# Two edge scatters of a graph-network kernel, issued with 128 lanes in place of 125

## The chip, the core and the metric

One Trainium2 chip, one of its cores. The metric is the device time of one execution in microseconds (us), the median of three runs. The core's engines are TensorE (PE; its weight loads are PEld), VectorE (DVE), ScalarE (ACT), GpSimd (POOL) and SyncE (SP); DMAs are issued by SP, ACT and POOL and carried by 16 DMA engines.

## What is computed

Four pre-normalised residual layers on a graph of 3125 nodes with 256 features and 50000 edges, all on the same edges `src`, `dst` (`dst` is sorted; the attention groups by `src`, the other layers by `dst`):

```
x = x + attention(relu(layernorm(x)), W, a_l, a_r, row=src, col=dst)   # 4 heads, softmax over the edges of a row
x = x + two_graph_convolutions(relu(layernorm(x)), src, dst, edge_weight)
x = x + edge_conditioned_conv(relu(layernorm(x)), src, dst, edge_attr_64)   # batch norm, residual
x = x + mesh_network(relu(layernorm(x)), edge_attr_3, src, dst)   # 3 steps of an edge and a node network
```

Each layer gathers a row of a table for every edge, makes a message of it, and sums the messages into the rows of the other endpoint.

## The kernel before

**Lists.** A segment sum is done as a product with a one-hot matrix: the edges are put into lists sorted by the tile of 125 nodes that they sum into (25 tiles), padded so that each unit of 256 edges (G = 2 blocks of 128) touches one tile. There are UNITS = 220 units, BLOCKS = 440 blocks, so a list has 56320 slots. The kernel makes two such lists itself, one by `src` and one by `dst`. The raw edges lie with P = 125 partitions of EC = 400 edges each; DVE computes every edge's slot (`find_places`), and the edge's data then has to go there.

**The scatter by `src`** moves one number per edge (4 B, `value`) into the DRAM list `by_src`. It is split: for KP = 224 of the 400 columns DVE builds one-hot rows (L1113, L1114, L1116, the hot loop) and PE sums them; the other 176 columns are 176 indirect DMAs of POOL (L648), each of which takes one column, one number in each of 125 partitions, to 125 slots. SP then loads the list (`lists_in["src"]`), DVE combines both parts into the gather indices SIDX (L1151 to L1157), and POOL starts the gathers of the maxima stage (`gather("max")`, L683).

**The scatter by `dst`** moves a record of REC = 72 numbers (288 B: a header of 8 and the 64 edge attributes). `scatter_records` (L653 to L662) is 400 indirect DMAs in 50 groups of CH = 8; a group's records lie in one of two slots, which SP fills by `load_records` (L545 to L550: one DMA for the attributes at L546, one for the headers at L549) once the scatters that last used that slot have landed (`scattered`). When all have landed, SP loads the headers back in two parts (`lists_in["dst"]`, 64 and 376 blocks, 32 B from each slot) into DH. POOL runs the whole scatter after the maxima stage, beside the attention stage, which needs no gathers: its rows were spilled to DRAM and ACT reloads them (`gat<-spill`, L842).

**Behind it.** DVE clears ACC (L1147), turns the first part into indices DIDX (`take_list(0)`, L1372, as `lists_ready["dst"]`), and POOL starts the gathers of the first convolution (`gather("l1a")`, L683: 440 indirect DMAs of 128 rows of 1 KB into a ring of RING = 4 units). In that pass each unit also has its one-hots turned by PE for later layers, and SP stores them (`store_turned`, L574, `turned_of<-msg`); DVE rewrites a slot of `stage` (L1397) only when the store made four units before has landed (`pre_stored`). The second part of the list is taken at unit LATE = 24.

All 3080 gathers on POOL have 128 partitions; the 576 scatters have 125.

Of the kernel before, what the change touches and what calls it, by code (L numbers as in the profile page):

```python
# [16 lines left out]
F32 = mybir.dt.float32  # L17
I32 = mybir.dt.int32
# [7 lines left out]
P = 125  # L26
# [10 lines left out]
BLOCKS = UNITS * G  # L37
EC = E // P
HW = 8
EA = 64  # L40
AK = 96
REC = HW + EA
CH = 8
# [87 lines left out]
def build(nc, x, src, dst, edge_attr_3, edge_attr_64, edge_weight, L0_gnn_W, L0_gnn_a_l, L0_gnn_a_r,  # L131
# [4 lines left out]

    by_dst = nc.dram_tensor("by_dst", (128 * BLOCKS, REC), F32, kind="Internal").ap()
    by_src = nc.dram_tensor("by_src", (128 * BLOCKS, 1), F32, kind="Internal").ap()
    rows_h = nc.dram_tensor("rows_h", (N + 128, AW), F32, kind="Internal").ap()
# [7 lines left out]
    with ExitStack() as ctx:  # L147
# [111 lines left out]
        place_of = {"dst": BT[0:P, 10 * EC:11 * EC].bitcast(I32), "src": BT[0:P, 11 * EC:12 * EC].bitcast(I32)}  # L259
        record = BT[0:P, 12 * EC:12 * EC + 2 * CH * REC].rearrange("p (s j c) -> p s j c", s=2, c=REC)  # L260
        AT = 12 * EC + 2 * CH * REC
# [19 lines left out]
        pad_out = sem("pad_out")  # L281
        slots_blank = sem("slots_blank")
        placed = sem("placed")
        attr_landed = [sem(f"attr_landed{r}") for r in range(2)]
# [226 lines left out]
        def _(sp):  # L511
# [24 lines left out]
            def spill_unit(v, r, on):  # L536
                sp.wait_ge(landed[r], (laps(v, r, RING) + 1) * 16 * G)
                sp.dma_start(spill[bass.ds(v * 128, 128), :], gat[:, r, :, :].rearrange("p g c -> p (g c)")
                             ).then_inc(spilled[r], 16)
                if isinstance(v, int) and v == EARLY - 1:  # L540
                    sp.wait_ge(placed, 2)
                    for k in range(2):
                        load_records(k, k)
# [79 lines left out]
        def _(pool):  # L623
            pool.iota(IOTA[:, :], pattern=[[1, UNITS]], base=0, channel_multiplier=0,
                      allow_small_or_imprecise_dtypes=True).then_inc(consts, 1)
            pool.iota(LOC, pattern=[[0, BLOCKS]], base=0, channel_multiplier=1,
                      allow_small_or_imprecise_dtypes=True).then_inc(slots_blank, 1)
            pool.iota(IOTAH[:, :], pattern=[[1, BLOCKS]], base=0, channel_multiplier=0,
                      allow_small_or_imprecise_dtypes=True).then_inc(consts, 1)
# [14 lines left out]

            pool.wait_ge(placed, 1)
            pool.wait_ge(pairs_blank, 16)
            for k in range(KP, EC):
                pool.indirect_dma_start(  # L648
                    by_src, bass.IndirectOffsetOnAxis(ap=place_of["src"][:, k:k + 1], axis=0),
                    value[:, k:k + 1], None).then_inc(pairs_out[(k - KP) // CH % 2], 16)  # L650

            def scatter_records():
                pool.wait_ge(placed, 2)  # L653
                pool.wait_ge(blank_out, 16 * (BLOCKS // 22))
                for v in range(EC // CH):
                    r = v % 2
                    pool.wait_ge(attr_landed[r], (v // 2 + 1) * 32)
                    for j in range(CH):
                        k = v * CH + j
                        pool.indirect_dma_start(  # L660
                            by_dst, bass.IndirectOffsetOnAxis(ap=place_of["dst"][:, k:k + 1], axis=0),
                            record[:, r, j, :], None).then_inc(scattered[r], 16)  # L662

# [235 lines left out]
        def _(dve):  # L899
# [10 lines left out]
            dve.memset(flat[:, 0:22 * REC].rearrange("p (j c) -> p j c", c=REC)[:, :, 0], -1.0).then_inc(blanked, 1)  # L910
            dve.wait_ge(slots_blank, 1)
            dve.tensor_copy(flat[:, 0:22 * REC].rearrange("p (j c) -> p j c", c=REC)[:, :, 1], LOC[:, 0:22]).then_inc(blanked, 1)

# [946 lines left out]
```

## Time and profile before

| | us |
| --- | --- |
| median of 3 runs (5854.11 to 5860.99) | 5859.37 |
| the profiled execution, its own time | 5857.11 |
| its span, first to last instruction | 5855.3 |
| POOL busy | 3641.4 |
| DVE busy | 4078.1 |
| PE busy | 4122.9 |
| ACT busy | 2311.1 |

The profile is of one execution. An engine's busy time is a union of its instructions; the sequencer's work (branches, semaphores, the issue of a DMA by SP or ACT) does not count as busy, but an indirect DMA of POOL does, since POOL computes its descriptors. The stages in order of time: scatter by `src` and first projection to 383 us, maxima to 965, attention to 1560, first convolution to 2250, second to 2920, edge-conditioned layer to 3540, then three mesh steps.

### The profile page before, as it was taken

The page shows a single profiled execution, that of the slowest core. Times are in us where ns is not written, and L with a number is a line of the kernel's source. Part 1 is how long each engine was busy: PE and PEld are TensorE (multiplying, and loading weights), DVE is VectorE, ACT ScalarE, POOL GpSimd, SP SyncE. Part 2 cuts the span into 40 slices and gives each one's busy share as a digit, 9 for nine tenths or more (in the row PEclk, how much of TensorE's full clock was granted, in tenths as well). Part 3 has the DMA queues.
Part 4 walks back from the last instruction along what each step waited for, and adds up shares of the span by engine and source line. Part 5 has one row for each costly group of instructions (what it writes and reads, how often), then busy time and mean ns, then how long its engine had stood idle before and what let it go on. Part 6 is the DMA issues. An engine that isn't in the chain of part 4 may idle for free.

```text
span 5855.3 us, 103850 instructions
## 1 busy us (share of the span) xinstructions
PE 4122.9 (70%) x20572; PEld 2856.3 (49%) x20573; DVE 4078.1 (70%) x13207; ACT 2311.1 (39%) x6796; POOL 3641.4 (62%) x3671
## 2 busy tenths in 40 slices
PE   4767666888556666777577776777777777777774
PEld 2226555665445543444344455555555555555552
DVE  8998876777755555333756557777777777777776
ACT  1039887873322221000111111455525555255552
POOL 3757767887667764777177750677607776077760
PEclk6786656778878887666699998999999999999997
DMA  6127666666476553333145531566506665066650
GB/s 207 20 78 213 204 190 173 151 148 166 111 161 184 182 175 91 105 105 105 43 129 131 131 99 31 158 183 181 163 28 178 183 180 162 23 186 181 181 150 22
DMA packets 631016, 803.23 MB, mean 137 GB/s; under 512 B 314180, under 2 KB 469303, under 8 KB 630868
## 3 DMA queue, kind: packets, MB, share of 16 engines
q0 software_dynamic: 172672, 419.96, 26.1%
q1 hardware_dynamic: 393404, 294.58, 17.2%
q10 hardware_dynamic: 64792, 87.10, 5.3%
q8 instruction: 46, 0.75, 0.1%
q14 instruction: 102, 0.84, 0.0%
HBM read 638.15 MB, written 160.91 MB: 136 GB/s over the span
## 4 chain that ended last, share of the span: by engine, by line
DVE 29%; issue 22%; POOL 16%; PE 10%; DMA 10%; DVEq 7%; ACT 5%; ACTq 0%; SPq 0%; POOLq 0%
POOL gat L683 16%; DVE msg L1553 6%; DMA gat<-rows,DIDX 6%; DVE small L1545 5%; PE ps L1682 4%; DVEq L364 4%; PE ps L1628 3%; ACT small L890 3%; DVE wide L1232 2%; DMA gat<-rows_h,SIDX 2%; DVE KEEP L1116 1%; ACT msg L803 1%; DVE KEEP L1114 1%; PE ps L1726 1%; DVE KEEP L1113 1%
## 5 line engine op out<-in xcount | busy, mean ns | idle before, releaser
L683 POOL DMA_INDIRECT gat<-rows,DIDX x2640 | 2512.4, 952 | 1583.6 <-issue 717.0
L1143 DVE TENSOR_TENSOR ACC<-ps,ACC 125x256 f32 (+2 forms) x1540 | 636.3, 413 | 836.7 <-PE ps L1682 581.6
L1682 PE MATMUL ps<-msg,ohw 128*125 128x258 f32 (+1 forms) x3520 | 1008.9, 412 | 9.4 <-ACT ohw L880 8.5
L1682 PE MATMUL ps<-gat,oh 128*125 128x256 f32 x1760 | 706.5, 541 | 386.8 <-DMA gat<-rows,DIDX 261.3
L1682 PEld LDWEIGHTS ps<-gat,oh 128*125 128x125 f32 x1760 | 414.6, 261 | 606.5 <-issue 321.9
L1682 PEld LDWEIGHTS ps<-msg,ohw 128*125 128x125 f32 x3520 | 640.2, 202 | 92.8 <-ACT ohw L880 12.5
L1817 PE MATMUL ps<-BT,DH 125*128 x1320 | 368.1, 279 | 416.6 <-DVE msg L1553 277.9
L803 ACT ACTIVATE msg<-oh,gat 128x125 f32<-128x125 f32 x1760 | 522.2, 385 | 240.5 <-DMA gat<-rows_h,SIDX 193.9
L880 ACT ACTIVATE ohw<-DH,small 128x125 f32<-128x125 bf16 x1320 | 454.6, 392 | 339.0 <-DVE small L1540 334.3
L660 POOL DMA_INDIRECT by_dst<-BT x400 | 497.0, 1243 | 127.4 <-issue 119.5
L886 ACT ACTIVATE msg<-msg 128x512 f32<-128x512 f32 x660 | 415.7, 630 | 396.0 <-DVE msg L1553 396.0
L683 POOL DMA_INDIRECT gat<-rows_h,SIDX x440 | 417.2, 948 | 197.1 <-issue 107.0
L1702 PE MATMUL ps<-IDENT,msg 128*125 128x128 f32 x1760 | 399.4, 398 | 191.1 <-ACT msg L803 119.7
L1545 DVE BATCH_NORM_STATS2 small<-msg 128x6 f32<-128x256 f32 x1320 | 494.2, 416 | 2.1 <-ACT msg L886 2.1
L1817 PEld LDWEIGHTS ps<-BT,DH 125*128 125x128 bf16 x1320 | 129.5, 98 | 686.9 <-issue 678.4
L1702 PEld LDWEIGHTS ps<-IDENT,msg 128*125 128x125 f32 x1760 | 343.6, 291 | 246.9 <-ACT msg L803 177.5
L1553 DVE TENSOR_TENSOR msg<-ps,gat 128x512 f32<-128x512 f32 x660 | 445.0, 674 | 13.5 <-PE ps L1820 8.6
L1131 DVE TENSOR_SCALAR oh<-IOTA,DH 128x125 f32<-128x125 f32 x1320 | 379.1, 347 | 0.0
L1818 PE MATMUL ps<-BT,DH 125*128 x1320 | 366.2, 277 | 0.0
L1820 PE MATMUL ps<-SH,DH 96*128 96x256 bf16 x1320 | 364.0, 276 | 0.0
L1819 PE MATMUL ps<-KEEP,DH 125*128 x1320 | 361.4, 274 | 0.0
L1682 PE MATMUL ps<-msg,oh 128*125 128x256 f32 x880 | 246.4, 403 | 147.0 <-issue 74.7
(287 smaller groups left out, 6921.4 us busy)
## 6 DMA issues: line engine op xcount, KB each, us to landing
DH<-turned_of SPq DMA_DIRECT2D x660, 192.0 KB, 2.5
spill<-gat SPq DMA_DIRECT2D x220, 260.0 KB, 3.0
gat<-spill ACTq DMA_DIRECT2D x220, 260.0 KB
gat<-rows,DIDX POOLq DMA_INDIRECT x2640
turned_of<-msg SPq DMA_DIRECT2D x220, 192.0 KB, 2.3
by_dst<-msg SPq DMA_DIRECT2D x20, 792.0 KB, 17.2
ohT<-by_dst SPq DMA_DIRECT2D x220, 64.0 KB, 2.2
BT<-in_edge_attr SPq DMA_DIRECT2D x50, 250.0 KB
```

The lines of the kernel that those rows point to most:

```text
L660: pool.indirect_dma_start(by_dst, bass.IndirectOffsetOnAxis(ap=place_of["dst"][:, k:k + 1], axis=0), record[:, r, j, :], None).then_inc(sc ...
L683: pool.indirect_dma_start(gat[:, r, g, 0:width], None, table, bass.IndirectOffsetOnAxis(ap=index[:, v * G + g:v * G + g + 1], axis=0)).the ...
L803: ins = act.activation(cand[:, r % 2, h, g, :], oh[:, r, g, 0:P], ACT.Identity, bias=gat[:, r, g, D + h:D + h + 1], scale=-BIG)
L880: ins = act.activation(ohw[:, o % 2, g, :], tring[:, k, g * 128:g * 128 + P], ACT.Copy, scale=small[:, 8 + o * 2 + g:9 + o * 2 + g])
L886: act.activation(msg[:, o, :, 0:D], msg[:, o, :, 0:D], ACT.Relu).then_inc(msg_relu, 1)
L1131: ins = dve.tensor_scalar(dest[:, r, g, 0:P], (IOTAB if dest is ohb else IOTA)[:, 0:P], head_[:, bass.ds(col, 1)], None if scale is None e ...
L1143: dve.tensor_tensor(A[:, bass.ds(t * aw, width)], psum[6 + r % 2][0:P, 0:width], A[:, bass.ds(t * aw, width)], ALU.add).then_inc(acc_done, 1)
L1545: ins = dve.bn_stats(small[:, 16 + g * 6:22 + g * 6], msg[:, o, g, 0:D])
L1553: dve.tensor_tensor(msg[:, o, :, 0:D], psum[2 + o % 2][:, :].rearrange("p (g f) -> p g f", g=G), gat[:, o, :, 0:D], ALU.add).then_inc(msgs, 1)
L1682: ins = pe.matmul(psum[6 + r % 2][0:P, 0:width], lhs(g), rhs(g), start=(g == 0), stop=(g == G - 1))
L1702: ins = pe.transpose(psum[2 + 2 * (r % 2) + h // 2][0:P, (h % 2) * 256 + g * 128:(h % 2) * 256 + g * 128 + 128], cand[:, r % 2, h, g, :], ...
L1817: pe.matmul(place, own_T, BTB[0:P, bass.ds(t * 2 * D, D)], start=True, stop=False)
```

## The change

The two DRAM lists get SPARE = 3 x 400 = 1200 more slots behind the 56320. The tiles that hold indices, values and records (all in BT) are named over all 128 partitions (`lanes_of`, `lanes_value`, `lanes_record`). POOL first sets partitions 96 to 127 of values and records to zero, and fills the indices by an iota whose lanes 125, 126 and 127 point at spare slots, each at its own; DVE overwrites lanes 0 to 124 with the real ones. A new semaphore `lanes_blank` orders this ahead of DVE's use of BT, of the scatters and of SP's first record load. All 176 + 400 scatters are then issued on 128 partitions. Record loads stay at 125 partitions. Nothing else changes.

```diff
--- before.py
+++ after.py
@@ -36,6 +36,7 @@
 UNITS = -(-MOST // RING) * RING
 BLOCKS = UNITS * G
 EC = E // P
+SPARE = (128 - P) * EC
 HW = 8
 EA = 64
 AK = 96
@@ -134,8 +135,9 @@
           L3_gnn_oe, L3_gnn_W2e, L3_gnn_b2e, L3_gnn_W1n, L3_gnn_b1n, L3_gnn_gn, L3_gnn_on, L3_gnn_W2n,
           L3_gnn_b2n, out):
-    by_dst = nc.dram_tensor("by_dst", (128 * BLOCKS, REC), F32, kind="Internal").ap()
-    by_src = nc.dram_tensor("by_src", (128 * BLOCKS, 1), F32, kind="Internal").ap()
+    to_dst = nc.dram_tensor("by_dst", (128 * BLOCKS + SPARE, REC), F32, kind="Internal").ap()
+    to_src = nc.dram_tensor("by_src", (128 * BLOCKS + SPARE, 1), F32, kind="Internal").ap()
+    by_dst, by_src = to_dst[0:128 * BLOCKS, :], to_src[0:128 * BLOCKS, :]
     rows_h = nc.dram_tensor("rows_h", (N + 128, AW), F32, kind="Internal").ap()
     spill = nc.dram_tensor("spill", (128 * UNITS, G * AW), F32, kind="Internal").ap()
     rows = nc.dram_tensor("rows", (N, D), F32, kind="Internal").ap()
@@ -257,7 +259,10 @@
         LOC = SH[:, 0:BLOCKS]
         list_i = DH[:, 0:BLOCKS].bitcast(I32)
         place_of = {"dst": BT[0:P, 10 * EC:11 * EC].bitcast(I32), "src": BT[0:P, 11 * EC:12 * EC].bitcast(I32)}
-        record = BT[0:P, 12 * EC:12 * EC + 2 * CH * REC].rearrange("p (s j c) -> p s j c", s=2, c=REC)
+        lanes_value = BT[:, HW * EC:(HW + 1) * EC]
+        lanes_of = {"dst": BT[:, 10 * EC:11 * EC].bitcast(I32), "src": BT[:, 11 * EC:12 * EC].bitcast(I32)}
+        lanes_record = BT[:, 12 * EC:12 * EC + 2 * CH * REC].rearrange("p (s j c) -> p s j c", s=2, c=REC)
+        record = lanes_record[0:P]
         AT = 12 * EC + 2 * CH * REC
         count = sb("count", [P, T])
         units_i = BT[:, AT + T:AT + 2 * T].bitcast(I32)
@@ -280,6 +285,7 @@
         pairs_blank = sem("pairs_blank")
         pad_out = sem("pad_out")
         slots_blank = sem("slots_blank")
+        lanes_blank = sem("lanes_blank")
         placed = sem("placed")
         attr_landed = [sem(f"attr_landed{r}") for r in range(2)]
         scattered = [sem(f"scattered{r}") for r in range(2)]
@@ -539,6 +545,7 @@
                              ).then_inc(spilled[r], 16)
                 if isinstance(v, int) and v == EARLY - 1:
                     sp.wait_ge(placed, 2)
+                    sp.wait_ge(lanes_blank, 4)
                     for k in range(2):
                         load_records(k, k)
@@ -625,6 +632,14 @@
                       allow_small_or_imprecise_dtypes=True).then_inc(consts, 1)
             pool.iota(LOC, pattern=[[0, BLOCKS]], base=0, channel_multiplier=1,
                       allow_small_or_imprecise_dtypes=True).then_inc(slots_blank, 1)
+            pool.wait_ge(slots_blank, 1)
+            pool.memset(lanes_value[96:128, :], 0.0).then_inc(lanes_blank, 1)
+            pool.wait_ge(lanes_blank, 1)
+            pool.memset(lanes_record[96:128], 0.0).then_inc(lanes_blank, 1)
+            pool.wait_ge(lanes_blank, 2)
+            for name in ("src", "dst"):
+                pool.iota(lanes_of[name], pattern=[[1, EC]], base=128 * BLOCKS - P * EC, channel_multiplier=EC
+                          ).then_inc(lanes_blank, 1)
             pool.iota(IOTAH[:, :], pattern=[[1, BLOCKS]], base=0, channel_multiplier=0,
                       allow_small_or_imprecise_dtypes=True).then_inc(consts, 1)
             pool.iota(IOTAB[:, :], pattern=[[1, 128]], base=0, channel_multiplier=0,
@@ -643,11 +658,12 @@
                                pattern=[[1, 128]], channel_multiplier=-1).then_inc(consts, 1)
             pool.wait_ge(placed, 1)
+            pool.wait_ge(lanes_blank, 4)
             pool.wait_ge(pairs_blank, 16)
             for k in range(KP, EC):
                 pool.indirect_dma_start(
-                    by_src, bass.IndirectOffsetOnAxis(ap=place_of["src"][:, k:k + 1], axis=0),
-                    value[:, k:k + 1], None).then_inc(pairs_out[(k - KP) // CH % 2], 16)
+                    to_src, bass.IndirectOffsetOnAxis(ap=lanes_of["src"][:, k:k + 1], axis=0),
+                    lanes_value[:, k:k + 1], None).then_inc(pairs_out[(k - KP) // CH % 2], 16)
             def scatter_records():
                 pool.wait_ge(placed, 2)
@@ -658,8 +674,8 @@
                     for j in range(CH):
                         k = v * CH + j
                         pool.indirect_dma_start(
-                            by_dst, bass.IndirectOffsetOnAxis(ap=place_of["dst"][:, k:k + 1], axis=0),
-                            record[:, r, j, :], None).then_inc(scattered[r], 16)
+                            to_dst, bass.IndirectOffsetOnAxis(ap=lanes_of["dst"][:, k:k + 1], axis=0),
+                            lanes_record[:, r, j, :], None).then_inc(scattered[r], 16)
             def gather(name, table, width, index):
@@ -909,6 +925,7 @@
             dve.wait_ge(blanked, 4)
             dve.memset(flat[:, 0:22 * REC].rearrange("p (j c) -> p j c", c=REC)[:, :, 0], -1.0).then_inc(blanked, 1)
             dve.wait_ge(slots_blank, 1)
+            dve.wait_ge(lanes_blank, 4)
             dve.tensor_copy(flat[:, 0:22 * REC].rearrange("p (j c) -> p j c", c=REC)[:, :, 1], LOC[:, 0:22]).then_inc(blanked, 1)
```

POOL at the program's start, before (SH, ACC and IOTAB are constant tables):

```order
L626 IOTA SH 128x440
L628 IOTA ACC 125x440
L630 IOTA IOTAB 128x128
L632 MEMSET ONES 128x128
L633 MEMSET IDENT 128x128
```

and with the change:

```order
L633 IOTA SH 128x440
L636 MEMSET BT 32x400
L638 MEMSET BT 32x1152
L641 IOTA BT 128x400 x2
L643 IOTA ACC 125x440
L645 IOTA IOTAB 128x128
L647 MEMSET ONES 128x128
```

Two memsets and two iotas on BT stand between the second and the third constant.

POOL's indirect DMAs, before (the last row closes the program):

```order
L648 DMA by_src<-BT 56320x1 x176
L683 DMA gat<-rows_h,SIDX 128x260 x440
L660 DMA by_dst<-BT 56320x72 x400
L683 DMA gat<-rows,DIDX 128x256 x2640
L147 UNCONDITIONAL_BRANCH
```

and with the change:

```order
L664 DMA by_src<-BT 57520x1 x176
L699 DMA gat<-rows_h,SIDX 128x260 x440
L676 DMA by_dst<-BT 57520x72 x400
L699 DMA gat<-rows,DIDX 128x256 x2640
L149 UNCONDITIONAL_BRANCH
```

Their number and order are the same, into larger lists.

DVE at the program's start, with what it waits for, before:

```order
L907 MEMSET DH 128x256
L908 MEMSET DH 128x4
L910 MEMSET msg 128x22 [waits blanked]
L912 COPY msg<-SH 128x22 [waits slots_blank]
L919 MEMSET Y 125x400 [waits consts,edges_in]
L921 CAST Y<-Y 125x400
```

and with the change:

```order
L923 MEMSET DH 128x256
L924 MEMSET DH 128x4
L926 MEMSET msg 128x22 [waits blanked]
L929 COPY msg<-SH 128x22 [waits lanes_blank,slots_blank]
L936 MEMSET Y 125x400 [waits consts,edges_in]
L938 CAST Y<-Y 125x400
```

The copy, the sixth of DVE's blanking steps, on which SP's first stores wait, now also waits for POOL's four.

## Rows read from the trace of the kernel before

**Rows 1.** Page, chain that ended last: shares of the span by line.

```profile
POOL gat L683 16%; DVE msg L1553 6%; DMA gat<-rows,DIDX 6%; DVE small L1545 5%; PE ps L1682 4%; DVEq L364 4%; PE ps L1628 3%; ACT small L890 3%; DVE wide L1232 2%; DMA gat<-rows_h,SIDX 2%; DVE KEEP L1116 1%; ACT msg L803 1%; DVE KEEP L1114 
```

**Rows 2.** One line: count, duration ns min/median/max, first and last start us.

```profile
L648 POOL DMA_INDIRECT by_src<-BT x176: 1182/1187/2096, 84.4 to 348.5; - x176
...
L660 POOL DMA_INDIRECT by_dst<-BT x400: 1182/1187/2308, 964.2 to 1587.2; - x134
...
  DMA BT<-BT: 8.0, 8
...
L683 POOL DMA_INDIRECT gat<-rows,DIDX x2640: 940/946/4828, 1612.9 to 5683.4; - x189
```

**Rows 3.** DMA, 250 to 340 us: packets, MB, share; then issues.

```profile
q0 software_dynamic: 1930, 0.10, 7.9%
...
by_src<-BT POOLq DMA_INDIRECT x61, 2.6
```

**Rows 4.** Lines of DVE, 214 to 348 us, then 351 to 379 us.

```profile
L1116 DVE TENSOR_SCALAR KEEP<-IOTAB,Y 125x128 f16<-125x128 bf16 x179 | 76.6, 428 | 0.0
...
L1116 DVE TENSOR_SCALAR KEEP<-IOTAB,Y 125x128 f16<-125x128 bf16 x41 | 13.0, 317 | 0.0
```

**Rows 5.** Timeline of SP, then of POOL, 345 to 390 us.

```profile
351.20 0.33 SPq L513 DMA_DIRECT2D SH<-by_src  x1
...
348.49 1.19 POOL L648 DMA_INDIRECT by_src<-BT  x1 [0.30 <-issue]
383.36 1.07 POOL L683 DMA_INDIRECT gat<-rows_h,SIDX  x1 [33.68 <-DVEq L1158]
```

**Rows 6.** Timeline, SP, DVE and POOL, 1560 to 1650 us.

```profile
1594.01 14.70 SPq L513 DMA_DIRECT2D DH<-by_dst  x2
...
1604.25 5.47 DVE L1147 MEMSET ACC<- 125x6500 f32 x1 [1.30 <-issue]
...
1612.34 0.22 DVE L1372 CAST DIDX<-DH 128x64 int32<-128x64 f32 x1
...
1612.89 0.98 POOL L683 DMA_INDIRECT gat<-rows,DIDX  x1 [24.53 <-DVEq L1373]
...
1631.95 0.95 POOL L683 DMA_INDIRECT gat<-rows,DIDX  x1 [0.30 <-issue]
1648.04 0.94 POOL L683 DMA_INDIRECT gat<-rows,DIDX  x1 [15.14 <-PE ps L1682]
```

**Rows 7.** DMA issues, 1590 to 1660 us: count, KB each, us to landing.

```profile
DH<-by_dst SPq DMA_DIRECT2D x1, 1504.0 KB, 49.7
```

**Rows 8.** Chain that ended last, 1612 to 1660 us: start, us, what.

```profile
1625.53 19.09 DMA turned_of<-msg
...
1651.29 2.92 DMA turned_of<-msg
```

**Rows 9.** Windows of line L683: us, POOL busy (issues), clock, DMA.

```profile
1700.00:1800.00 100.00, 75.71 (x80) 0.87 0.61 185
```

**Rows 10.** SP: timeline from 1380 us, then waits, 960 to 1600 us.

```profile
1401.25 0.28 SPq L546 DMA_DIRECT2D BT<-in_edge_attr  x1
...
SPq L560 <- DMA by_dst<-BT: 24.6, 1, 24.6
```

**Rows 11.** DMA queues, 1401.2 to 1409.9 us: packets, MB, share.

```profile
q1 hardware_dynamic: 2010, 0.29, 20.5%
```

**Rows 12.** Chain that ended last, 930 to 1620 us, by line.

```profile
by line: PE ps L1682 26.3%; issue 13.9%; PE ps L1726 6.8%; DMA gat<-spill 5.9%; PE ps L1715 5.0%; DVE KEEP L1267 4.2%; DVE msg L1310 3.8%; ACT KEEP L832 2.6%; POOL gat L683 2.6%; DVE oh L1222 2.5%; PE ps L1628 2.1%; DVE KEEP L1264 1.7%; DVE
```

**Rows 13.** Timeline of POOL, then of DVE, the first 10 us.

```profile
1.20 0.49 POOL L626 IOTA SH<- 128x440 f32 x1
...
2.27 0.19 POOL L632 MEMSET ONES<- 128x128 f32 x1
...
3.44 0.29 POOL L642 TENSOR_SCALAR_AFFINE_SELECT LTRI<-ONES 128x128 f32<-128x128 f32 x1
...
8.66 0.39 DVE L919 MEMSET Y<- 125x400 f32 x1 [4.55 <-DMA Y<-in_dst]
```

## The prediction, written before the change was run

> **What bounds the kernel now.** I read the chain that ended last first. Its largest single line is POOL's gathers [rows 1]: in the later passes the rate at which POOL issues indirect DMAs is the rate of the kernel. The changed instructions are not in that line, so the question is where the chain runs while POOL scatters. The list of single lines [rows 2] gives the durations: a scatter takes 1187 ns (median), whether it moves 4 B (L648) or 288 B (L660) per lane, and a gather 946 ns with 1 KB per lane. Size is not what differs; lanes (125 against 128) and direction are. Behind each lie 0.30 us of issue, so the pitch is 1.49 us for a scatter and 1.25 us for a gather; 80 gathers in a full 100 us [rows 9] say the same.
>
> *Scatter by `src`.* The chain is in DVE's hot loop, not in POOL: the last scatter starts at 348.5, SP loads the list at 351.2, and the gathers start at 383.4 on DVE's release [rows 5], 32 us after that load was ordered. What POOL does to DVE counts, though: L1116 ran 179 times in the 134 us with scatters and 41 times in the 28 us without [rows 4], that is 0.749 against 0.683 us a turn, and its mean falls from 428 to 317 ns.
>
> *Scatter by `dst`.* It runs from 964.2 to 1587.2 [rows 2] beside the attention, whose chain is PE, DVE and the reloads; L660 is not in it [rows 12]. Only its end matters: SP waits 24.6 us for the last scatters [rows 10] and orders the two list loads at 1594.0 [rows 6]. The large one lands 49.7 us later [rows 7], at about 1644. The first gather of the convolution starts at 1612.9, just behind DVE's clear (1604.25, 5.47 us) and the cast to indices (1612.34), so DVE's own work holds it, not the list [rows 6]. But the first store of `turned_of`, issued at 1625.5 on SP's queue behind the large load, takes 19.09 us to land where a later one takes 2.92 [rows 8]; DVE may not rewrite that slot before, PE gets no one-hot, and POOL, its ring of four full, stands still for 15.14 us until 1648.04 [rows 6]. From there on it issues without gaps [rows 9], so those 15 us are lost for good.
>
> **The change, part by part.**
>
> *The duration of a scatter.* No row shows 128 lanes in a scatter. The bounds are 1187 ns (nothing changes) and 946 ns (a gather's, with 128 lanes) [rows 2]. What decides is the traffic: in 90 us, 61 scatters made 1930 packets and 0.10 MB [rows 3], 32 packets and about 1640 B each, though 125 lanes hold 500 B. Sixteen shares of 25 descriptors of 4 B and 16 completions would be 16 x 25 x 4 + 64 = 1664 B; an even split, 8 descriptors a share, would be some 560 B. So I take it that 25 lanes go to each of 5 engines and the other 11 get as many fillers; with 128 lanes it is 8 for each of 16, fewer descriptors for POOL to write. I take the lower end, 946 ns, a pitch of 1.25 us.
>
> The Trainium skill (DMA: Bandwidth & Descriptors, "Why a DMA increments its semaphore by 16 and not by 1") states such a rule: the engines used are the largest number up to 16 that divides the slowest dimension, which makes 5 of 125 and 16 of 128. The same section names an exception, in which a GpSimd DMA spreads any number of partitions over all 16; by it nothing would change here, which is the first rival below. The bytes in the rows speak for the rule and against the exception.
>
> *By `src`:* 176 x 0.24 = 42 us less, so the last scatter starts at about 306. Nothing waits for it; the hot loop is 32 us longer already. In the loop DVE lost (0.749 - 0.683) x 179 = 11.8 us to 90 scatters (134 / 1.49), 0.13 us for each. After the change (306 - 214) / 1.25 = 74 scatters lie in it: 9.7 us. That is **-2 us**. The bounds: -4, if a scatter with fewer descriptors stalls DVE less, and +5, if the shorter pitch falls badly on DVE's turns (0.22 us a scatter, twice the 0.11 us by which L1116's mean is longer beside scatters: 16.3 us against 11.8).
>
> *By `dst`:* 400 x 0.24 = 96 us less, if POOL alone set the pace. It will not quite: SP loads records only when the scatters of two groups before have landed. A load ordered at 1401.25 [rows 10] has all its 2000 packets moved 8.7 us later [rows 11]. A group takes 8 x 1.49 = 11.9 us now, and POOL waited for a load 8 times in 50, 8.0 us in all [rows 2]; at 8 x 1.25 = 10 us, and since a scatter lands 2.6 us after its issue [rows 3], 1.3 us into the next group, 8.7 us are left, so about every second group will wait. I take 10 to 12 us a group, 11 as the middle: the scatter ends near 964 + 550 = 1514, at earliest 1470, at latest 1565. In each case the large load (49.7 us) has landed before the first `turned_of` store at 1625.5. SP has nothing else queued in between. So that store lands in 3 us, DVE and PE go on, and POOL's idle time of 15.1 us goes. What is late next is POOL itself: **-15.1 us**, passed on whole since it issues without a gap to the pass's end. The first gather stays where it is, behind the clear and the cast.
>
> *Beside the attention:* scatters and record loads come denser for 550 us and stop earlier, and the large load may overlap the end of the attention (1530). Reloads are what could notice. I cost it at 0, with -5 and +6 as bounds: they hold 5.9% of that chain's 690 us, 41 us [rows 12], and some 15% of it either way is 6 us.
>
> *The set-up:* two memsets (400 and 1152 elements in a partition) and two iotas on POOL. By an iota of 440 in 0.49 us and a memset of 128 in 0.19 [rows 13], about 0.5 + 1.4 + 0.9 = 2.8 us. POOL's last constant now starts at 3.44; it moves to 6.3. DVE first needs it at 8.66, where it waits for the edges' DMA [rows 13]. Queued behind DVE's copy are SP's first stores and loads, under 1 us later, all used after 80 us. Cost 0; without that cover, +3. The three extra rows of a scatter (864 B) and SP's wait for `lanes_blank`, long passed, cost 0.
>
> Sum: -2 - 15.1 = -17.1. The profiled execution took 5857.11, so 5840.0; the median of the three runs shown is 2.3 above it: **5842 us**. A measurement of this kernel can tell about 0.2%, 12 us, from no change.
>
> **Rivals.**
>
> 1. *The scatter does not get shorter* (direction costs it, not lanes, or the 125 lanes were spread evenly already). For it: every row of a scatter has 125 lanes and every row of a gather 128, so direction is not excluded. Against it: the 1640 B per scatter. Time: 5859 to 5860. Chance 0.10.
> 2. *The record loads take the pace.* For it: SP's loads have 1 us or less to spare. If a group still took 12 us or more, the scatter would end near 1570, the large load would land near 1625, and part of the stall would stay: -2 - 7 = 5850. Against: only 8 groups wait now. Chance 0.07.
> 3. *Slower: the reloads of the attention pay.* Mechanism: scatter data go to all 16 engines instead of 5, denser, and every reload is as late as its slowest engine. Place: `gat<-spill`, L842, which holds 5.9% of 690 us = 41 us of the chain [rows 12]. It decides from the point at which these pieces grow by 17 / 41 = 40%; if they double, +41 - 17 = +24: 5883. Against: the bytes are the same, and the load on the busiest engines falls. Chance 0.06.
> 4. *More than forecast:* with the scatters gone by 1514 and evenly spread, the reloads get shorter by a quarter: another -10, 5832. Chance 0.07.
>
> **How the numbers follow.** The forecast has 0.70, with its own range 5833 to 5850 (-17 with -4 and +5 for DVE, -5 and +6 for the reloads, some 3 for the runs' own spread). The range over the cases, **5831 to 5860**, takes in rivals 1 and 2 and leaves out most of 3 and a part of 4. Faster by over 0.2% (below 5847.6): most of the forecast (0.64), rival 4 and a little of 2: 0.73. Slower by over 0.2%: 0.05, from rival 3. Within: 0.22.
>
> **What would show it.** In the profile after: scatters at about 946 ns and 1.25 us apart, and some 580 B of traffic each by `src`; the last one by `src` near 306; L1116's turns without scatters from there on; POOL waiting for BT<-BT in far more than 8 groups; the last scatter by `dst` near 1510 and the list loads ordered behind it; the first gather of the convolution still right behind the clear and the cast, near 1611; no pause of 15 us in it; the first `turned_of` store landed in 3 us. Wrong would be: scatters at 1187 ns; a pause that stays, or one of the same length elsewhere in the first convolution; an attention longer than before by more than 5 us; a hot loop that ends later than 379.

## The result, and the profile after

The changed kernel took 5828.5 us (median of 5 runs, 5824.65 to 5830.49) against 5859.76 for the kernel before (5 runs, 5854.11 to 5861.06): ratio 0.9947, 95% interval [0.9933, 0.9962]. That is 31 us less, not 17, and below the range of 5831 to 5860. The profiled execution took 5828.05 us with a span of 5826.3, 29.0 below the span before.

Single lines of the changed kernel (L664 is the scatter by `src`, L676 the one by `dst`, L699 a gather), in the form of [rows 2]:

```profile
L664 POOL DMA_INDIRECT by_src<-BT x176: 954/1062/2351, 84.1 to 319.0; - x176
...
DMA to landing us min/median/max: 2.1/2.2/8.1
...
L676 POOL DMA_INDIRECT by_dst<-BT x400: 952/959/1417, 952.6 to 1492.4; - x134
...
  DMA BT<-BT: 13.6, 17
```

A scatter by `dst` takes 959 ns, where it took 1187: the number of lanes is the cause, not the direction. A scatter by `src` takes 954 ns at least, but 1062 in the median: something holds POOL there. DMA of the changed kernel, 220 to 310 us, answers to [rows 3]:

```profile
q0 software_dynamic: 2076, 0.04, 1.7%
...
by_src<-BT POOLq DMA_INDIRECT x65, 2.2
```

Again 32 packets each, but about 600 B (0.04 MB / 65) in place of 1640, and queue 0 holds the DMA engines for 1.7% of the time, not 7.9%.

The end of that stage: the hot loop's lines on DVE beside scatters (211 to 318 us), then POOL's timeline at its last scatter and first gather of the maxima (compare [rows 4, 5]):

```profile
L1130 DVE TENSOR_SCALAR KEEP<-ACC,Y 125x440 f16<-125x440 f16 x155 | 49.5, 320 | 0.0
L1131 DVE TENSOR_SCALAR KEEP<-IOTAB,Y 125x128 f16<-125x128 bf16 x155 | 46.7, 301 | 0.0
L1133 DVE TENSOR_SCALAR KEEP<-IOTAB,Y 125x128 f16<-125x128 bf16 x154 | 46.1, 300 | 0.0
```

```profile
317.67 1.07 POOL L664 DMA_INDIRECT by_src<-BT  x1 [0.30 <-issue]
319.05 1.07 POOL L664 DMA_INDIRECT by_src<-BT  x1 [0.30 <-issue]
370.09 1.06 POOL L699 DMA_INDIRECT gat<-rows_h,SIDX  x1 [49.97 <-DVEq L1175]
```

155 turns in 107 us are 0.69 us a turn, with the scatters running; before it was 0.749 with them and 0.683 without, by these counts (from the start times 0.746 and 0.689). The line that had lengthened most, L1116 before and L1133 now, is back at 300 ns from 428. In the loop DVE loses nothing to a scatter now, and the first gather starts at 370.09, not 383.36: **13.3 us** come from here, where I had put 2.

The second place, timelines of the changed kernel around the end of the scatter by `dst`, SP first, then POOL (compare [rows 6]):

```profile
1495.31 6.25 SPq L519 DMA_DIRECT2D DH<-by_dst  x2
...
1492.38 0.96 POOL L676 DMA_INDIRECT by_dst<-BT  x1 [0.30 <-issue]
1597.02 0.98 POOL L699 DMA_INDIRECT gat<-rows,DIDX  x1 [103.69 <-DVEq L1390]
1598.30 0.96 POOL L699 DMA_INDIRECT gat<-rows,DIDX  x1 [0.30 <-issue]
```

DMA issues of the changed kernel, from 1490 us and then from 1606 us (compare [rows 7, 8]):

```profile
DH<-by_dst SPq DMA_DIRECT2D x1, 1504.0 KB, 38.1
...
turned_of<-msg SPq DMA_DIRECT2D x14, 192.0 KB, 2.3
```

The lists are ordered 99 us earlier and have landed long before the convolution; its first stores land in 2.3 us, and POOL's longest pause inside it is 0.3 us, where it was 15.14. Read off the same marks in both timelines (us):

| | before | after | difference |
| --- | --- | --- | --- |
| first gather of the maxima | 383.4 | 370.1 | -13.3 |
| first scatter by `dst` | 964.2 | 952.6 | -11.6 |
| first gather of the convolution | 1612.9 | 1597.0 | -15.9 |
| end of POOL's gathers in it | 2181.8 | 2151.5 | -30.3 |
| end of the span | 5855.3 | 5826.3 | -29.0 |

### The profile page after: what moved, and what is told of

The parts are those of the page before. It is cut to its first block, busy times and chain, and to the rows that moved or that the text cites. A ratio compares the mean times of both kernels' runs of the same rounds, so it can differ in the third digit from the quotient of the medians.

```text
span 5826.3 us, 103856 instructions
## 1 busy us (share of the span) xinstructions
PE 4125.9 (71%) x20572; PEld 2857.7 (49%) x20573; DVE 4062.6 (70%) x13207; ACT 2309.0 (40%) x6796; POOL 3522.5 (60%) x3675
## 4 chain that ended last, share of the span: by engine, by line
DVE 27%; issue 23%; POOL 17%; PE 11%; DMA 10%; DVEq 6%; ACT 5%; SPq 0%; ACTq 0%; POOLq 0%
POOL gat L699 17%; DMA gat<-rows,DIDX 6%; DVE msg L1570 6%; DVE small L1562 5%; PE ps L1699 5%; DVEq L370 3%; PE ps L1645 3%; ACT small L906 3%; DMA gat<-rows_h,SIDX 2%; DVE KEEP L1130 1%; PE ps L1743 1%; DVE KEEP L1131 1%; DVE KEEP L1133 1%; ACT msg L819 1%; DMA spill<-gat 1%
## 5 line engine op out<-in xcount | busy, mean ns | idle before, releaser
L699 POOL DMA_INDIRECT gat<-rows,DIDX x2640 | 2513.4, 952 | 1648.5 <-issue 714.2
L1699 PE MATMUL ps<-msg,ohw 128*125 128x258 f32 (+1 forms) x3520 | 1004.9, 410 | 10.1 <-ACT ohw L896 8.5
L699 POOL DMA_INDIRECT gat<-rows_h,SIDX x440 | 417.1, 948 | 215.1 <-issue 105.9
L676 POOL DMA_INDIRECT by_dst<-BT x400 | 405.5, 1014 | 135.6 <-issue 122.0
## 6 DMA issues: line engine op xcount, KB each, us to landing
by_dst<-msg SPq DMA_DIRECT2D x20, 792.0 KB, 16.8
```

Of the source, the lines that this page charges most:

```text
L676: pool.indirect_dma_start(to_dst, bass.IndirectOffsetOnAxis(ap=lanes_of["dst"][:, k:k + 1], axis=0), lanes_record[:, r, j, :], None).then_ ...
L699: pool.indirect_dma_start(gat[:, r, g, 0:width], None, table, bass.IndirectOffsetOnAxis(ap=index[:, v * G + g:v * G + g + 1], axis=0)).the ...
L1699: ins = pe.matmul(psum[6 + r % 2][0:P, 0:width], lhs(g), rhs(g), start=(g == 0), stop=(g == G - 1))
```

## The experiments

All are on one core, and a ratio is to runs of the kernel before that were timed beside the experiment. e5, e6, e10, e13 and e14 are single executions, used for their traces. The first theory, A: the extra gain lies in the first stage, since DVE's loss beside the scatters by `src` is gone.

### One scatter alone

In e1 the scatter by `dst` goes back to 125 lanes, in e2 the one by `src`:

```diff
-                            to_dst, bass.IndirectOffsetOnAxis(ap=lanes_of["dst"][:, k:k + 1], axis=0),
-                            lanes_record[:, r, j, :], None).then_inc(scattered[r], 16)
+                            to_dst, bass.IndirectOffsetOnAxis(ap=lanes_of["dst"][0:P, k:k + 1], axis=0),
+                            lanes_record[0:P, r, j, :], None).then_inc(scattered[r], 16)
```

> Scatter by src with 128 lanes, scatter by dst back at 125. Theory A (the extra 14 us beyond the forecast come from the first stage: the shorter scatter no longer holds up DVE's hot loop): the first gather of the maxima starts near 370 as in the changed kernel instead of 383, the scatter by dst ends about 13 us earlier than before (near 1575), the stall of 15 us behind the list load stays, total 5859.8 - 13 = 5847. Rival B (the extra comes from the attention stage, through the scatter by dst): the first gather stays at 383 or 380, total 5857 to 5860.

> Scatter by dst with 128 lanes, scatter by src back at 125. Theory A: hot loop as before, 0.746 us a turn beside scatters, first gather of the maxima near 383; the scatter by dst ends 95 us earlier, POOL's pause of 15.1 us in the first convolution is gone, attention about 3 us shorter: total 5859.8 - 15 - 3 = 5842. Rival B: 5829 to 5833.

e1: 5848.26 us, ratio 0.9973 [0.9964, 0.9982]. e2: 5842.61, ratio 0.9961 [0.9945, 0.9976]. Of 5859 these are 16 and 23 us, with intervals of 5 and 9 either way; the traces say more sharply where each lies. e1's first gather of the maxima starts at 370.0, its turns are 0.690 us, and the pause in the convolution stays. Its scatter by `dst`, and POOL's timeline at the pause:

```profile
L676 POOL DMA_INDIRECT by_dst<-BT x400: 1172/1181/1757, 952.2 to 1570.1; - x134
```

```profile
1631.93 0.94 POOL L699 DMA_INDIRECT gat<-rows,DIDX  x1 [16.16 <-PE ps L1699]
```

e2's first gather is at 382.9, its turns are 0.748 us, and it has no pause. So theory A holds: each scatter moves its own place and leaves the other alone. At the end of the convolution's gathers e1 stands at 2166.4 (-15.4) and e2 at 2167.3 (-14.5), -29.9 together against the -30.3 of the change. That this sum fits so closely is luck in part: each of the three holds 4 to 5 us of a shorter attention, a stage that varies by more than that (below).

### The lists late again

The changed kernel, with SP's list loads held back until 20 of 25 tiles of the convolution's table are projected, about as late against the convolution as before:

```diff
+            sp.wait_ge(projected, T * PHASES.index("l1a") + 20)
```

> The changed kernel, but SP orders the two list loads only when 20 of the 25 tiles of the first convolution's projection are through, as late against the convolution as before. Theory A (the 15 us of the first convolution come from where the large list load lies on SP's queue): the pause of about 15 us in POOL's gathers comes back, total 5828.5 + 15 = 5843. Rival B (they come from something else that the shorter scatter brings, such as less traffic beside the projection): no pause, 5829.

> The changed kernel again, as the reference for the next one on the same chip: 0.9947 of before, about 5834 if before is 5865 here.

> The kernel with the late list loads again, beside the changed kernel. Theory A (the pause of 15 us in the gathers is a loss of as much): 12 to 15 us above the changed kernel. Rival B (part of the pause is made good, by an attention and projection without the list load beside them): 3 to 8 us above.

> The changed kernel once more. Theory S (the stall that the early lists take away is worth its 15 us to the end): this run lies 12 to 17 us below the next one in the medians, and the attention is of equal length in both traces, within 3 us. Theory R (late lists are also easier on the attention's reloads, which end while the large load runs, so that only about half of the stall is a net gain): 5 to 9 us in the medians, and the attention with early lists some 6 us longer than with late ones (543 against 537).

> The changed kernel with the list loads held back until 20 tiles of the convolution's table are projected, once more. Theory S: pause of 15 us in the first convolution, time 12 to 17 us above the run before it, attention as long as in that run. Theory R: pause of 15 us, time 5 to 9 us above, attention 537 us.

The pause came back each time, 15.0, 14.7 and 15.15 us. e3's timelines of SP and POOL, and of the chain that ended last what lies between them:

```profile
1573.33 12.16 SPq L519 DMA_DIRECT2D DH<-by_dst  x2
...
1624.76 0.94 POOL L700 DMA_INDIRECT gat<-rows,DIDX  x1 [15.04 <-PE ps L1700]
```

```profile
1602.74 18.59 DMA turned_of<-msg
```

| pair | early lists | late lists | late, less early |
| --- | --- | --- | --- |
| first (the changed kernel and e3, each as a ratio to before) | 0.9947 | 0.9953 | 3.5 |
| e8, e9 | 5826.96 | 5834.64 | 7.7 |
| e15 | 5824.35 | 5836.65 | 12.3 |

From the start of the convolution's first gather to the end of its last the early lists took 554.5, 554.5 and 554.8 us and the late ones 567.9 to 568.4: that stage pays some 14 us for them. The medians show 7.8 of these in the mean of the three. The traces hold a candidate: from the first scatter by `dst` to the convolution's first gather the early lists took 644.4, 637.6 and 646.2 us, the late ones 637.3, 638.4 and 642.1, 3.5 us less in the mean; but the three early ones alone differ by 9. Neither theory S (the whole 15 us count) nor theory R (half of them) is settled.

### Whose queue

The kernel before, but the large list load is issued by ACT, not by SP, at the same time:

```diff
-            for k in range(2):
+            for k in range(1):
...
+            for r in range(2):
+                act.wait_ge(scattered[r], EC // CH // 2 * 16 * CH)
+            act.dma_start(DH[:, :].rearrange("p (b c) -> p b c", c=HW)[:, SPLITS[1] * G:BLOCKS, :],
```

> The kernel before, scatters at 125 lanes, with the large list load taken from SP's queue and issued by ACT behind the projection, at about 1604 where SP had it at 1594. Theory A (the first stores of turned_of waited in SP's queue behind it): the pause of 15 us in the gathers goes or falls below 5, total 5860 - 12 = 5848. Rival B (the 48128 pieces of 32 B hold all DMA engines, whatever the queue): the store still takes about 19 us or more, the pause stays, total 5860 to 5865.

5847.07 us, ratio 0.9984 [0.9974, 0.9993], so 9 us less, 4 to 15 by the interval; the pause shrinks from 15 us to 2.31. e11's timeline of POOL, then its DMA issues from 1590 to 1680 us:

```profile
1638.48 1.03 POOL L683 DMA_INDIRECT gat<-rows,DIDX  x1 [2.31 <-PE ps L1687]
```

```profile
turned_of<-msg SPq DMA_DIRECT2D x22, 192.0 KB, 2.7
DH<-by_dst ACTq DMA_DIRECT2D x1, 1504.0 KB, 40.4
```

The large load was issued at 1604 and ran for 40.4 us, so beside the first stores, as before; but they were no longer behind it in SP's queue. The median store lands in 2.7 us, and one issued at 1629.6 in 5.4, at 1635, while the load lands at 1644.5. Before, the store landed at 1644.6, 0.4 us behind the load (1644.2). So it is the place in the queue that makes the store wait for the load; sharing the DMA engines with it costs 2 to 3 us of the 19.

The Trainium skill (DMA: Bandwidth & Descriptors, "Two DMAs through the same engine are not ordered") says that within one queue of a DMA engine descriptors start in order; these runs agree, 18.59 us behind the load (e3) against 5.4 us beside it (e11).

### More columns for POOL

With DVE unharmed by scatters, the split can move: KP 208 in place of 224, so 192 scatters and 16 turns fewer.

> The changed kernel with 16 more columns moved from DVE's one-hot loop to POOL's scatters (KP 208, 192 scatters). In the changed kernel the loop ends at 365.9 and the last scatter starts at 319.0. Theory A (the loop alone sets the stage's end, and scatters are free for it): loop ends 16 x 0.69 = 11 us earlier, near 354, last scatter near 341: total 5828.5 - 11 = 5817.5. Rival B (the longer scatter or its list load becomes the end): gain below 3 us.

5822.31 us (5820.46 to 5828.36), ratio 0.9929 [0.9915, 0.9942], the lowest median of all kernels here. POOL still ends first (last scatter 341.25), and the first gather comes at 359.12, 11 us earlier, as theory A there says. The median is 6 us below the changed kernel's, the ratio 0.0018 (10.5 us) below its ratio; the intervals of the two overlap, so the traces show the 11 us and the times do not.

```profile
341.25 1.07 POOL L664 DMA_INDIRECT by_src<-BT  x1 [0.30 <-issue]
359.12 1.06 POOL L699 DMA_INDIRECT gat<-rows_h,SIDX  x1 [16.80 <-DVEq L1175]
```

### Why DVE loses nothing: number of lanes

A share is what one DMA engine gets of a scatter. Each expectation names its theories; two are at stake. Theory C: the loss vanished because scatters and turns now run in step. Theory D: DVE is held for as long as POOL writes descriptors, and 128 lanes give each share fewer. e5 tries to push the scatters apart with four semaphore increments of POOL behind each; then the scatter by `src` on 126 and 127 lanes (`[0:126, ...]`, `[0:127, ...]`), whose remaining lanes write nothing.

> The changed kernel with four semaphore increments of POOL behind each scatter by src, which lengthen its period beside DVE's hot loop without changing what it writes. Natural period 1.25 us with 128 lanes and 1.49 with 125; two turns of the loop take 1.378. Theory C (the engines fall in step, and the one with the shorter period waits; what DVE loses depends on the period): if the period gets over 1.38 us, DVE's turn is pulled up to half of it, 0.745 at 1.49, the loop ends up to 8 us later than 365.9. Theory D (what DVE loses depends on the number of descriptors that a scatter writes, 16 x 9 here against 16 x 26): the turn stays 0.69 at any period and the loop ends at 365 to 366.

> The changed kernel with the scatter by src on 127 lanes (two spare lanes in place of three). Theory A (a scatter's time goes by the descriptors of a share: the lanes are dealt to the largest number of engines up to 16 that divides them, 25 each for 125, 8 for 128; (1187 - 954) / 17 = 14 ns a descriptor): 127 is prime, so one engine gets all, a scatter takes about 954 + 119 x 14 = 2.6 us, 176 of them end near 84 + 176 x 2.9 = 595 and the total rises by about 225 us. Rival B (any number of lanes below 128 falls back to the same slower way): 1187 ns, loop as before the change, total about 13 us above the changed kernel.

> The scatter by src on 126 lanes: 14 engines by 9 lanes. Theory A (13.3 ns a descriptor of a share, from 1187 ns at 25 and 2546 at 127): 954 + 13 = 967 ns where nothing holds POOL up, hot loop as in the changed kernel (turn 0.69, first gather of the maxima near 370). Rival B (only 128 gets the short way): 1187 ns or more and 383.

e5 (5824.14 us) left the distance of two scatters at 1.38 us, so it said nothing on C. 126 lanes (5826.55 us) act like 128, and 127 cost 307 us (6135.89), where 225 were expected: the scatters came 2.85 us apart, as expected, but every eighth another 3.2 us later, and why is open. Single lines of the two, 126 first, then for 127 its DMA of 250 to 340 us and its timelines of POOL and DVE from 300 us:

```profile
L664 POOL DMA_INDIRECT by_src<-BT x176: 980/1068/2274, 84.2 to 320.2; - x176
```

```profile
L664 POOL DMA_INDIRECT by_src<-BT x176: 2542/2546/3598, 84.0 to 665.9; - x176
```

```profile
q0 software_dynamic: 1312, 0.23, 40.9%
...
by_src<-BT POOLq DMA_INDIRECT x29, 5.5
```

```profile
304.46 2.55 POOL L664 DMA_INDIRECT by_src<-BT  x1 [0.31 <-issue]
...
304.90 2.10 DVE L1131 TENSOR_SCALAR KEEP<-IOTAB,Y 125x128 f16<-125x128 bf16 x1
305.13 1.91 DVE L1133 TENSOR_SCALAR KEEP<-IOTAB,Y 125x128 f16<-125x128 bf16 x1
305.35 1.80 DVE L1130 TENSOR_SCALAR KEEP<-ACC,Y 125x440 f16<-125x440 f16 x1
307.07 0.29 DVE L1131 TENSOR_SCALAR KEEP<-IOTAB,Y 125x128 f16<-125x128 bf16 x1
```

0.23 MB over 29 scatters is 8 KB each: 127 lanes in one share, with 15 like it of fillers (16 x 127 x 4 B = 8.1 KB). The single records show it too: for each scatter 16 packets of 100 B with 125 lanes, of 36 with 126, of 508 (in two pieces) with 127 and of 32 with 128. So 125 lanes go 5 ways (25 in a share), 126 go 14 ways (9), 127 one way, 128 sixteen ways (8), and the scatter lasts by the share: 1187, 980, 2546 and 954 ns. From 25 to 127 that is (2546 - 1187) / 102 = 13.3 ns a descriptor.

The Trainium skill (DMA: Bandwidth & Descriptors, "Why a DMA increments its semaphore by 16 and not by 1") gives the rule of the largest number up to 16 that divides the slowest dimension, with 127 going to one engine; the durations and the traffic agree in all four cases. The exception named there, for some direct copies issued by GpSimd, does not show in these scatters.

DVE, whose three instructions of a turn take some 0.30 us each, stands some 1.4 us beside each 127-lane scatter (1.8 to 2.1 us for an instruction). That looked like theory D.

### Why DVE loses nothing: the distance of the scatters

To move the distance, POOL clears a few numbers nobody reads behind each scatter, one memset after the other, two or four of them, in the changed kernel (e13) and in the one before (e14, whose edit with two is shown):

```diff
+                for i in range(2):
+                    if k > KP or i > 0:
+                        pool.wait_ge(further, (k - KP) * 2 + i)
+                    pool.memset(unread[:, :], 0.0).then_inc(further, 1)
```

> The changed kernel, with two small memsets (24 elements in one partition, a tile of their own) that POOL runs behind every scatter by src, one after the other, so that scatters come further apart and not at every second turn of DVE's hot loop (1.378 us at 0.69 a turn). Theory D (DVE is held while POOL writes a scatter's descriptors; nothing at 8 or 9 a share): the turn beside scatters stays within 0.69 to 0.70 us whatever the distance, 176 scatters end some 176 x the added time later. Theory C (nothing is lost because scatters and turns run in step): at a distance that is no multiple of a turn, some 1.5 to 1.7 us, the turn goes back to 0.73 to 0.75 us. The time of the kernel stays within 5828 +- 12 in both.

> The same with four such memsets behind every scatter, so a distance of some 1.7 to 2.1 us. Theory D: turn 0.69 to 0.70 us beside scatters. Theory C: 0.72 to 0.75 us at a distance that is no multiple of the turn. The hot loop ends near 365 by D, near 375 by C.

> The kernel before (125 lanes) with two small memsets behind each scatter by src. Before, the distance of two scatters (1.491 us) is exactly two turns of DVE's hot loop (0.7459), and with 128 lanes the distances seen were two turns (1.378, 1.392) and three (2.07). Theory D (each 125-lane scatter holds DVE for some 0.11 us, whatever the distance): scatters 1.187 us long, 1.6 to 1.66 us apart, turn 0.69 x 1.62 / (1.62 - 0.114) = 0.742 us; the sum of DVE's loss over the scatters in the loop 0.11 us each. Theory C (the loss of 0.114 us is what is missing between POOL's own distance of 1.49 and two turns of 0.69; at another distance it is another): POOL waits for the third turn, 2.07 us apart, turn 0.69 us, scatters longer than 1.3 us in the records, no loss; or a loss clearly other than 0.11 us.

> The same with four memsets behind each scatter: POOL's own distance is some 2.0 us. Theory D: turn about 0.69 x 2.0 / (2.0 - 0.114) = 0.732 us. Theory C: distance 2.07, three turns, turn 0.69 us, no loss. Theory D says scatters of 1.187 us with one stretched instruction of DVE in each, theory C none stretched.

The times are 5833.43, 5888.35, 5897.15 and 5942.96; in the last three POOL's scatters end last in the stage (at 419.7, 404.6 and 452.9), so the times say nothing here and what counts is DVE. The table is worked out from the start times of scatters and turns in the traces, with a turn of 0.689 us when nothing disturbs it. POOL's own distance is the most frequent one ahead of the hot loop (90 to 200 us); the loss is the distance in the loop less the turns in it:

| kernel | in a share | POOL's own distance, us | in the loop, us (how many) | turns in it | DVE's loss, us |
| --- | --- | --- | --- | --- | --- |
| before | 25 | 1.49 | 1.49 (83 of 87) | 2.00 | 0.112 |
| e14, two memsets | 25 | 1.65 | 1.67 (24 of 79) | 2.00 | 0.292 |
| the same run | 25 | 1.65 | 2.07 (47 of 79) | 3.00 | 0.002 |
| e14, four memsets | 25 | 1.99 | 2.13 or 2.19 (61 of 69) | 2.95 or 3.03 | 0.10 |
| after | 8 | 1.26 | 1.38 (63 of 74) | 2.00 | 0.001 |
| e13, two memsets | 8 | 1.39 | 1.39 (77 of 84) | 2.00 | 0.013 |
| e13, four memsets | 8 | 1.73 | 2.07 (64 of 70) | 3.00 | 0.002 |
| e6, 127 lanes | 127 | 2.85 | 2.85 (71 of 83) | 2.07 | 1.42 |

The two states of e14 with two memsets, in POOL's and DVE's timelines, first about 250 us, then about 320 us (L1119 opens a turn):

```profile
250.87 1.20 POOL L650 DMA_INDIRECT by_src<-BT  x1
...
252.53 1.20 POOL L650 DMA_INDIRECT by_src<-BT  x1
...
249.87 0.59 DVE L1119 TENSOR_SCALAR KEEP<-ACC,Y 125x440 f16<-125x440 f16 x1
...
250.82 0.35 DVE L1119 TENSOR_SCALAR KEEP<-ACC,Y 125x440 f16<-125x440 f16 x1
...
251.54 0.59 DVE L1119 TENSOR_SCALAR KEEP<-ACC,Y 125x440 f16<-125x440 f16 x1
```

```profile
319.08 1.44 POOL L650 DMA_INDIRECT by_src<-BT  x1
...
321.15 1.44 POOL L650 DMA_INDIRECT by_src<-BT  x1
...
320.40 0.34 DVE L1119 TENSOR_SCALAR KEEP<-ACC,Y 125x440 f16<-125x440 f16 x1
...
321.10 0.34 DVE L1119 TENSOR_SCALAR KEEP<-ACC,Y 125x440 f16<-125x440 f16 x1
...
321.78 0.34 DVE L1119 TENSOR_SCALAR KEEP<-ACC,Y 125x440 f16<-125x440 f16 x1
...
322.47 0.34 DVE L1119 TENSOR_SCALAR KEEP<-ACC,Y 125x440 f16<-125x440 f16 x1
```

At 250 the scatters keep their 1.20 us, come 1.67 apart, and two turns are drawn out to 1.67. At 320 the same 125-lane scatters last 1.44 us, come 2.07 apart, and three turns run at 0.69 each. The run changes over once, at 259. The same instructions, the same 25 descriptors, and the loss is 0.29 or nothing. So **theory D falls** as I put it for the loop, and with it my constant loss for each scatter.

What fits most rows is C in this form: in the loop a whole number of turns lies between two scatters, and where POOL's own distance does not fit, one of the two engines stands. Before, POOL's own 1.187 + 0.30 = 1.49 us is more than two turns (1.38), and DVE stood for the missing 0.11. With 128 lanes its own distance, 0.954 + 0.30 = 1.25, is less than two turns, and POOL stands: 1.07 us a scatter, 0.12 more than it needs.

Two rows do not fit. In e14 with four memsets POOL's own distance, 1.99, is less than three turns (2.07), so by C only POOL should stand; it did, for 0.14 to 0.20 us, but DVE lost 0.10 as well, close to what D forecast. Whether the memsets themselves have a part in that is open. One turn in three is drawn out there, 0.45 us into a scatter:

```profile
252.04 1.20 POOL L650 DMA_INDIRECT by_src<-BT  x1
...
252.49 0.74 DVE L1120 TENSOR_SCALAR KEEP<-IOTAB,Y 125x128 f16<-125x128 bf16 x1
```

With 127 lanes four turns would fit into 2.85 us, and only two ran. And e13 can't separate the theories: its distances of 1.39 and 2.07 are whole numbers of turns, to 0.013 us, and D's forecast of 0.69 to 0.70 us a turn was met in both (0.695 and 0.690). No run has 8 descriptors in a share with POOL's own distance clearly above a whole number of turns, 1.5 us say. So a rival stands: that a scatter of 8 descriptors holds DVE for nothing, whatever the distance.

Ahead of the loop, where DVE has no such regular turns, the traces speak for the rival. The loop's first turn starts at 211.0 to 211.6 us in all twelve traces with 8 or 9 in a share, though their scatters come 1.26 to 1.73 us apart; at 213.3 to 214.3 in all six with 25, which come 1.49 to 1.99 apart; and at 230.8 with 127. There the descriptors count, and the distance does not.

The Trainium skill (SBUF — State Buffer, "Who interferes with whom") states a mechanism that may lie behind this: DVE's `tensor_scalar` in a two-port mode and POOL share a pair of ports as an exclusive lock, and whoever issues first holds it for the whole instruction while the other blocks. These runs agree that either engine can be the one that stands (POOL 1.07 or 1.44 us in place of 0.95 or 1.20, DVE 0.29 us or 1.42). They do not agree that POOL holds it for a whole scatter: one of 1.20 us cost DVE 0.29 us at most, and in the other state nothing. That the port is the cause no run here shows.

## Why the prediction was wrong, step by step

- *The duration of a scatter*: right. 954 to 959 ns where 946 was taken, 600 B each where 560 was forecast. Rival 1 is out.
- *By `src`*: **this is the step that failed**. I carried DVE's loss of 0.13 us per scatter over as a constant, 74 x 0.13 = 9.7 us left of 11.8, with a bound of -4. It was no constant: with 125 lanes it was 0.112 us in this kernel and 0, 0.10 or 0.29 in e14, and the shorter scatter takes away all of it. 90 scatters x 0.112 = 10.1 us in the loop, and 3.0 us ahead of it, which I had put at nothing, where the first turn moves from 214.3 to 211.3; there DVE's `KEEP<-X,MV,RS` falls from a mean of 519 to 431 ns over 25 instructions, 2.2 us of it. Measured -13.3, predicted -2. That the loss went with this change is shown (e1, e2); whether because POOL's distance fell below two turns, or because 8 descriptors hold DVE for nothing, is open for the 10.1, and for the 3.0 it is the descriptors. My bound of -4 named that second way and made it far too small. The rows had a sign that the two engines go in step: a distance of 1.49 and a turn of 0.749 us are 1 to 2, and I read only the means. The last scatter came at 319.0, not 306, since POOL now waits for DVE.
- *By `dst`*: right in kind. Groups take (1492.4 - 952.6) / 399 x 8 = 10.8 us (11 forecast); POOL waited for records 17 times (more than 8, fewer than "every second group"). The end at 1492, not 1514, is that and the earlier start by 11.6 us. Rival 2 is out.
- *The stall*: right in place and mechanism, -15.1 forecast; 15.14 us of pause gone, and back with late lists, gone with another queue. Of the 15 us, 14 stay to the end of the convolution, but the medians of three comparisons show 4 to 12 of them, so "passed on whole" is not shown for the kernel's time.
- *Beside the attention*: from the first scatter by `dst` to the convolution's first gather 648.7 us before, 644.4 after: -4, inside the -5 to +6 that I gave. Rival 3 (slower reloads) is out. The 125-lane kernels e10, e11 and before have 648.6 or 648.7, e14 has 655.2 and 648.5; the changed kernel had 637.6 to 646.2. Rival 4 had the sign. But e1, with the scatter by `dst` unchanged, has 643.6, and e13, with it changed, 651.7 and 646.9: one kernel's traces differ by 9, and that the change shortens the attention is not shown.
- *The set-up*: right. The four instructions were to take 2.8 us on POOL and took 2.4 (0.43, 1.05 and 0.88 for the two iotas), its last constant moves from 3.44 to 5.99, and DVE's first step on the edges, still released by their DMA, starts at 8.46 (8.66 before).

> The kernel before again, for a second trace of its attention stage. From the first gather of the maxima on, that stage (first one-hot to the reciprocal of its sums) took 547 us in the trace of before and 537 to 546 in six traces with a changed scatter. If the 4 us that the attention is shorter in the changed kernel come from the scatters, it takes about 547 again; if they are the spread of the runs, it may take as little as 540.

e10, the kernel before once more, took 5858.59 us, with a turn of 0.746 us and a pause of 16.8 us. Its first gather of the maxima starts at 382.9, 0.5 us from before; the end of the convolution's gathers, 2186.3, lies 4.5 us later than before. So the -13.3 is steady, and the marks behind the attention are good to some 5 us.

Summed over this pair of traces: -13.3 in the first stage, of which -11.6 reach the scatter by `dst`, -4.3 beside the attention, -14.4 in the convolution, +1.3 after it: -29.0. The medians' -31 has an interval of 22 to 39 us less. Of the 14 us by which the forecast missed it, 11 are the first stage. The measured time missed the range by 2.5 us, less than the attention alone varies; the wrong step would be as wrong had it fallen inside.

## What to carry to other kernels

The cost of an indirect scatter issued by GpSimd went by how its lanes divide: 125 or 127 lanes are worth filling up to 128 with lanes that write to spare rows, even if nobody waits for POOL. Where two engines hold each other up, don't multiply a loss per operation: compare the distances of both in the timeline, since a small change of one can remove the whole loss, or more than double it, as here (0.11 us to 0 and to 0.29). And before a large load of small pieces is issued, look at what comes behind it in the same queue, since another engine's queue or an earlier order took away 13 to 15 us of wait here.

## What the hardware showed that was not expected

- The engine that stands is not fixed: with the same instructions in one run DVE lost 0.29 us a scatter until 259 us, and afterwards POOL lost 0.42 (2.07 us apart for its own 1.65; 0.24 of it in the scatter, 1.44 for 1.20). What throws it from the one state to the other is open.
- One lane fewer than 128 made a scatter 2.7 times as long (2546 against 954 ns) and the kernel 5% slower, two lanes fewer did next to nothing (980 ns).
